# Two operations moved forward in the opening, and the down projection fed, ordered and closed in another way

### What is the reference?

```python
def _L0_cond_ref(Efou, y, weight):
    w = scale * weight[:, :, :, 0] * y[:, None, :]
    dnorm = jax.lax.rsqrt(jnp.sum(w * w, axis=2, keepdims=True) + 1e-08)
    w = w * dnorm
    x = jnp.einsum('boi,bil->bol', w, E)
...
def _L1_ffn_ref(x, clip_x, clip_down, w_gate, w_up, w_down):
    xq = _act_fake_quant(x, clip_x[0])
    gate = jnp.einsum('bsh,ih->bsi', xq, _weight_fake_quant(w_gate))
    up = jnp.einsum('bsh,ih->bsi', xq, _weight_fake_quant(w_up))
    h = _act_fake_quant(jax.nn.silu(gate) * up, clip_down[0])
    return jnp.einsum('bsi,hi->bsh', h, _weight_fake_quant(w_down))
...
x = x + _L0_ffn_ref(_L0_cond_ref(x, cond_1024, ...), ...)
x = x + _L1_ffn_ref(_L1_cond_ref(cond_1024, x, ...), ...)
```

### Which lines change?

In the opening, ScalarE's square root goes ahead of the first high part of x's second half, and `scaled_hi(1)` ahead of the tanh table load; on VectorE `scaled_lo(1)` goes ahead of `mixed_lo(1)`. In the down stage, the list of pieces, its engines and each engine's order are new: VectorE and ScalarE round, and widen all but two pieces, which GpSimd widens after VectorE has rounded its last one. VectorE computes the output scale `dsc` after its pieces instead of after the first. TensorE takes the chunks in the order 2, 5, 0, 3, 4, 1 for the first batch and 5, 2, 3, 0, 4, 1 for the second. Output (1, 1) is scaled by ScalarE into a spare tile and added by GpSimd, and its store stands behind that of (2, 0). Nine matmuls instead of five keep TensorE busy ahead of the down stage.

```diff
@@ -100,11 +100,16 @@
-    pieces = [(0, 0, 0, "dve", "dve"), (0, 0, 1, "dve", "pool"), (0, 1, None, "act", "act"),
-              (0, 2, None, "dve", "pool"), (0, 3, None, "dve", "dve"), (0, 4, None, "act", "act"),
-              (None, IF, None, "act", "pool"),
-              (1, 0, None, "dve", "dve"), (1, 1, None, "dve", "pool"), (1, 2, None, "act", "act"),
-              (1, 3, None, "dve", "pool"), (1, 4, None, "act", "act")]
+    pieces = [(0, 2, None, "dve", "dve"), (None, IF, None, "dve", "dve"), (0, 0, 0, "act", "act"),
+              (0, 3, None, "act", "dve"), (0, 0, 1, "act", "act"), (0, 4, None, "dve", "act"),
+              (0, 1, None, "act", "act"),
+              (1, 2, None, "dve", "act"), (1, 3, None, "dve", "act"), (1, 0, None, "dve", "pool"),
+              (1, 4, None, "dve", "act"), (1, 1, None, "dve", "pool")]
+    chunks = [[2, IF, 0, 3, 4, 1], [IF, 2, 3, 0, 4, 1]]
+
+    def piece(b, i, h=None):
+
+        return next(q for q in pieces if q[:3] == (b, i, h))
     def piece_for(n, i):
@@ -330,6 +335,7 @@
         rounded = {e: sem(f"rounded_{e}") for e in ("dve", "act")}
         hq_ready = {e: sem(f"hq_ready_{e}") for e in ("dve", "act", "pool")}
         yT_ps, yT_ready, stored = sem("yT_ps"), sem("yT_ready"), sem("stored")
+        dsc_ready, scaled_out, yT_pool = sem("dsc_ready"), sem("scaled_out"), sem("yT_pool")
         def blocks(bank):
             return ps[:, bank, :].rearrange("p (c n) -> p c n", c=DC)
@@ -426,17 +432,19 @@
                     sp.dma_start_transpose(wT[:, :, i * P:i * P + m],
                                            w8[k][0:m, i * D:(i + 1) * D]).then_inc(w8_turned, 16)
-            for n in range(NH - 1):
-                for c in range(DC):
-                    sp.wait_ge(yT_ready, n * DC + c + 1)
-                    sp.dma_start(out[n, c], x1T[:, n, c, :]).then_inc(stored, 16)
-            n = NH - 1
-            sp.wait_ge(yT_ready, n * DC + 1)
-            sp.dma_start(out[n, 0], x1T[:, n, 0, :]).then_inc(stored, 16)
+            def store(n, c):
+                sp.dma_start(out[n, c], x1T[:, n, c, :]).then_inc(stored, 16)
+
+            for m, (n, c) in enumerate(((0, 0), (0, 1), (1, 0), (2, 0), (2, 1), (3, 0))):
+                sp.wait_ge(yT_ready, m + 1)
+                store(n, c)
+                if (n, c) == (2, 0):
+                    sp.wait_ge(yT_pool, 1)
+                    store(1, 1)
             for k in range(2):
                 s = slice(k * D, (k + 1) * D)
-                sp.wait_ge(yT_ready, n * DC + 2 + k)
-                sp.dma_start(out[n, 1, :, s], x1T[:, n, 1, s]).then_inc(stored, 16)
+                sp.wait_ge(yT_ready, 7 + k)
+                sp.dma_start(out[NH - 1, DC - 1, :, s], x1T[:, NH - 1, DC - 1, s]).then_inc(stored, 16)
             sp.wait_ge(stored, 16 * (NH * DC + 1))
@@ -494,9 +502,9 @@
             unscaled_hi()
             x0a_hi(0)
             x0a_hi(1)
-            x0b_hi(0)
             act.wait_ge(s2_ready, 1)
             act.activation(col("rt", 0, 4), col("s2", 0, 4), ACT.Sqrt).then_inc(rt_ready, 1)
+            x0b_hi(0)
             x0b_hi(1)
             act.wait_ge(wa1T_ps, 1)
             copy(wa1T[:], blocks(2), wa1T_ready)
@@ -506,8 +514,8 @@
             act.wait_ge(m_ps, 1)
             copy(mh[:], blocks(3), mh_ready)
             x1_hi(1)
+            scaled_hi(1)
             act.activation(col("junk"), ones[:, 0:1], ACT.Tanh)
-            scaled_hi(1)
             mixed_hi(1)
             layer0_out(0)
             mixed_hi(2)
@@ -625,13 +633,32 @@
                 copy(downT[:, :, c * P:(c + 1) * P],
                      ps[:, down_bank[c], :].bitcast(BF16)[:, 0:IC * P].rearrange("p (i n) -> p i n", i=IC), downT_ready)
             act.wait_ge(ih_ready, 1)
-            for q in pieces:
-                if q[3] == "act":
-                    act.activation(piece_of(hi8, hir, q), piece_of(hid, hidr, q), ACT.Copy,
-                                   scale=col("ih")).then_inc(rounded["act"], 1)
-                if q[4] == "act":
-                    act.wait_ge(rounded[q[3]], rounded_upto(q, q[3]))
-                    copy(piece_of(hq, hqr, q), piece_of(hi8, hir, q), hq_ready["act"])
+
+            def quantise(*which):
+                q = piece(*which)
+                act.activation(piece_of(hi8, hir, q), piece_of(hid, hidr, q), ACT.Copy,
+                               scale=col("ih")).then_inc(rounded["act"], 1)
+
+            def widen(*which):
+                q = piece(*which)
+                act.wait_ge(rounded[q[3]], rounded_upto(q, q[3]))
+                copy(piece_of(hq, hqr, q), piece_of(hi8, hir, q), hq_ready["act"])
+
+            quantise(0, 0, 0)
+            quantise(0, 3)
+            widen(0, 0, 0)
+            quantise(0, 0, 1)
+            widen(0, 0, 1)
+            quantise(0, 1)
+            widen(0, 4)
+            widen(0, 1)
+            widen(1, 2)
+            widen(1, 3)
+            widen(1, 4)
+            act.wait_ge(dsc_ready, 1)
+            act.wait_ge(yT_ps, 2 * DC)
+            act.activation(upc[:, 0, 0:HALF], ps[:, 2 * DC - 1, :], ACT.Copy,
+                           scale=col("dsc", DC - 1)).then_inc(scaled_out, 1)
         @block.vector
         def _(dve):
@@ -723,8 +750,8 @@
             scale_rows(1)
             dve.wait_ge(mh_ready, 1)
             low(flat(ml[:]), ps[:, 3, :], flat(mh[:]), ml_ready)
+            scaled_lo(1)
             mixed_lo(1)
-            scaled_lo(1)
             scale_h0()
             layer0_add(0)
             mixed_lo(2)
@@ -1013,19 +1040,33 @@
                 dve.scalar_tensor_tensor(out=t, in0=ps[:, out_bank(n, c, s), s], scalar=col("dsc", c), in1=t,
                                          op0=ALU.mult, op1=ALU.add).then_inc(yT_ready, 1)
-            for q in pieces:
-                if q[3] == "dve":
-                    dve.tensor_scalar(piece_of(hi8, hir, q), piece_of(hid, hidr, q), col("ih"), None,
-                                      ALU.mult).then_inc(rounded["dve"], 1)
-                if q[4] == "dve":
-                    dve.wait_ge(rounded[q[3]], rounded_upto(q, q[3]))
-                    dve.tensor_copy(piece_of(hq, hqr, q), piece_of(hi8, hir, q)).then_inc(hq_ready["dve"], 1)
-                if q == pieces[0]:
-                    link(dve.tensor_scalar(col("dsc", 0, 2), wsc[:, 12:14], col("hs"), None, ALU.mult))
+            def quantise(*which):
+                q = piece(*which)
+                dve.tensor_scalar(piece_of(hi8, hir, q), piece_of(hid, hidr, q), col("ih"), None,
+                                  ALU.mult).then_inc(rounded["dve"], 1)
+
+            def widen(*which):
+                q = piece(*which)
+                dve.wait_ge(rounded[q[3]], rounded_upto(q, q[3]))
+                dve.tensor_copy(piece_of(hq, hqr, q), piece_of(hi8, hir, q)).then_inc(hq_ready["dve"], 1)
+
+            quantise(0, 2)
+            widen(0, 2)
+            quantise(None, IF)
+            widen(None, IF)
+            widen(0, 3)
+            quantise(0, 4)
+            quantise(1, 2)
+            quantise(1, 3)
+            quantise(1, 0)
+            quantise(1, 4)
+            quantise(1, 1)
+            dve.tensor_scalar(col("dsc", 0, 2), wsc[:, 12:14], col("hs"), None, ALU.mult).then_inc(dsc_ready, 1)
+            dve.wait_ge(dsc_ready, 1)
             for n in range(NH):
                 for c in range(DC):
-                    if (n, c) == (NH - 1, DC - 1):
-                        break
+                    if (n, c) in ((1, DC - 1), (NH - 1, DC - 1)):
+                        continue
                     dve.wait_ge(yT_ps, DC * n + c + 1)
                     down_out(n, c)
             for k in range(2):
@@ -1111,10 +1152,18 @@
                 pool.tensor_tensor(hidden(u), upc[:, m % 2, :], sil[:, u % 4, :], ALU.mult).then_inc(hid_pool, 1)
             pool.wait_ge(hid_pool, len(POOL_UNITS))
             pool.wait_ge(ih_ready, 1)
-            for q in pieces:
-                if q[4] == "pool":
-                    pool.wait_ge(rounded[q[3]], rounded_upto(q, q[3]))
-                    pool.tensor_copy(piece_of(hq, hqr, q), piece_of(hi8, hir, q)).then_inc(hq_ready["pool"], 1)
+
+            def widen(*which):
+                q = piece(*which)
+                pool.wait_ge(rounded[q[3]], rounded_upto(q, q[3]))
+                pool.tensor_copy(piece_of(hq, hqr, q), piece_of(hi8, hir, q)).then_inc(hq_ready["pool"], 1)
+
+            pool.wait_ge(rounded["dve"], sum(q[3] == "dve" for q in pieces))
+            widen(1, 0)
+            widen(1, 1)
+            pool.wait_ge(scaled_out, 1)
+            pool.tensor_tensor(x1T[:, 1, DC - 1, :], upc[:, 0, 0:HALF], x1T[:, 1, DC - 1, :],
+                               ALU.add).then_inc(yT_pool, 1)
         @block.tensor
@@ -1505,12 +1554,12 @@
             pe.wait_ge(downT_ready, 1)
             pe.wait_ge(hm_ready, NMAX + 1)
             spread_max(col("hm"), HMAX_BANK).then_inc(hmT_ps, 1)
-            keep_warm(WARM_BANK, 5)
```

(17 more changed lines are left out.)

### What did one profiled run look like?

The page is one execution under the profiler, slowest core; times in us unless marked ns, Lnnn a source line. Parts: engine busy times, 40 slices in busy tenths (PEclk is TensorE's granted clock), DMA queues, the critical chain, the costliest instruction groups (busy, mean ns, idle before and its releaser), DMA issues.

```text
span 210.6 us, 3671 instructions
## 1 busy us (share of the span) xinstructions
PE 200.6 (95%) x1398; PEld 168.4 (80%) x1402; DVE 163.1 (77%) x335; ACT 112.8 (54%) x180; POOL 95.4 (45%) x103
## 2 busy tenths in 40 slices
PE   7989999999999999999999999999999899989694
PEld 2778898889999999999999999999999554434232
DVE  3386788996689478697696886958679699988995
ACT  5288655661347536173181541905418699973970
POOL 3017314430003518059288294693962009673570
PEclk9999999999999999999999999999999999999999
DMA  5999402910000000000101001000000000000028
GB/s 147 356 396 372 178 2 78 324 39 0 3 0 0 3 0 0 3 2 5 33 3 25 9 2 37 3 12 19 3 0 0 2 3 0 2 0 3 0 85 314
DMA packets 12305, 12.96 MB, mean 62 GB/s; under 512 B 3968, under 2 KB 9600, under 8 KB 12288
## 3 DMA queue, kind: packets, MB, share of 16 engines
q1 hardware_dynamic: 12144, 12.72, 18.1%
q10 hardware_dynamic: 144, 0.01, 0.1%
HBM read 9.91 MB, written 2.10 MB: 57 GB/s over the span
## 4 chain that ended last, share of the span: by engine, by line
PE 70%; DVE 18%; ACT 4%; DMA 3%; issue 2%; SPq 1%; POOL 1%; DVEq 0%; ACTq 0%
PE ps L1141 49%; PE ps L1457 9%; DMA xn<-in_x 3%; PE ps L1310 3%; DVE hi L1018 2%; PE ps L1522 2%; PE ps L1125 2%; PE ps L1362 2%; DVE hmax L975 2%; DVE hq L1022 1%; DVE downT L821 1%; DVE ctl L647 1%; ACT xh L451 1%; PE ps L1275 1%; PE ps L1281 1%
## 5 line engine op out<-in xcount | busy, mean ns | idle before, releaser
L542 ACT ACTIVATE prob<-prob 128x512 f32<-128x512 f32 x32 | 19.8, 620 | 35.4 <-DVE prob L844 35.4
L1141 PE MATMUL ps<-xh,x1h 128*128 128x256 f32 x128 | 37.0, 289 | 0.1
L1089 POOL TENSOR_TENSOR ptl<-prob,pth 128x512 fp32r<-128x512 f32 x16 | 20.3, 1296 | 35.4 <-ACT pth L451 35.4
L1141 PE MATMUL ps<-xh,x1l 128*128 128x256 f32 x128 | 36.1, 282 | 0.0
L1141 PE MATMUL ps<-xl,x1h 128*128 128x256 f32 x128 | 36.1, 282 | 0.0
L1141 PE MATMUL ps<-vh,ptl 128*128 128x258 f32 x112 | 31.6, 282 | 0.0
L821 DVE TENSOR_REDUCE downT<-ps 128x256 f32<-128x1024 f32 x16 | 19.4, 1214 | 10.4 <-PE ps L1141 10.4
L1141 PEld LDWEIGHTS ps<-xh,x1h 128*128 128x128 f32 x128 | 24.4, 190 | 0.6 <-DVE xl L802 0.6
L1141 PEld LDWEIGHTS ps<-xl,x1h 128*128 128x128 f32 x128 | 24.4, 191 | 0.0
L1141 PEld LDWEIGHTS ps<-xh,x1l 128*128 128x128 f32 x128 | 24.4, 191 | 0.0
L1089 POOL TENSOR_TENSOR ptl<-prob,xh 128x512 fp32r<-128x512 f32 x13 | 16.5, 1300 | 17.2 <-ACT xh L451 17.2
(11 more groups left out here) (226 smaller groups left out, 554.9 us busy)
## 6 DMA issues: line engine op xcount, KB each, us to landing
xTs<-in_x_turned SPq DMA_DIRECT2D x4, 512.0 KB, 9.1
result<-x1T SPq DMA_DIRECT2D x7, 256.0 KB, 2.1
xn<-in_x SPq DMA_DIRECT2D x4, 256.0 KB, 5.9
xn<-in_x SPq DMA_DIRECT2D x2, 512.0 KB, 7.7
wdn<-in_L_ffn_w_down SPq DMA_DIRECT2D x1, 704.0 KB, 6.3
wgn<-in_L_ffn_w_gate SPq DMA_DIRECT2D x1, 640.0 KB, 4.5
wun<-in_L_ffn_w_up SPq DMA_DIRECT2D x1, 640.0 KB, 5.4
a<-in_L_ffn_aux_weight SPq DMA_DIRECT2D x2, 256.0 KB, 6.1
```

The costliest lines, as they stand in the source:

```text
L542: act.activation(prob[:, 2 * k:2 * k + 2, :], prob[:, 2 * k:2 * k + 2, :], ACT.Exp, scale=ATT_SCALE).then_inc(p_ready, 1)
L1089: pool.tensor_tensor(ptl[:, g % 2, 2 * k:2 * k + 2, :], prob[:, 2 * k:2 * k + 2, :], pth[g % 2][:, 2 * k:2 * k + 2, :].bitcast(F32), ALU.s ...
L1141: last = pe.matmul(dst, a, b, start=(n == 0), stop=(n == len(passes) - 1))
```

### How fast was the old version?

| what | us |
|---|---|
| median of 3 runs (211.73 to 211.93) | 211.78 |
| the profiled execution, its own time | 212.41 |
| its span | 210.6 |
| TensorE busy | 200.6 (95%) |
| VectorE, ScalarE, GpSimd busy | 163.1, 112.8, 95.4 |
| opening, wait for the load of x that the chain of waits shows (to 10.10) | 6.28 |
| down: reciprocal of the maximum done | 194.30 |
| down, VectorE: rounding 1024 columns; widening 1024 columns (GpSimd idle meanwhile) | 0.73; 0.69 |
| down, ScalarE: rounding 1024 columns; widening 1024 columns | 1.13; 1.06 |
| down, GpSimd: widening 1024 columns while VectorE rounds or widens | 1.51 |
| down: last scale and add ends on VectorE | 208.1 |

### What did the forecast say?

Waits ahead of TensorE were taken to bound the opening, the feed of TensorE and VectorE's nine closings the down stage. Sum: 211.78 - 0.95 (opening) - 0.5 (down stage) = 210.3 us, range 209.6 to 211.3.

### What happened to the run time?

The kernel needs nearly the same time, 0.46% less.

The median is 210.84 us (210.64 to 211.23, 7 runs), against 211.78 us (211.42 to 212.30, 7 runs) for the kernel before. The ratio is 0.9954, 95% interval 0.9942 to 0.9966: the change takes off 0.94 us by the medians. The profiled execution took 211.1 us with a span of 209.3. Its partner of before took 212.41, above all seven timed runs of that kernel, so the spans differ by 1.3 us, more than the medians do; a part of what the two traces show apart is not the change's.

The account below looks back on a forecast made before the run.

Parts of the forecast that it names:

- The root waits behind a load that it does not need: Opening: the root, moved forward, is done near 9.2 instead of taken at 10.64; TensorE gains 0.8 us, about 0.5 remaining.
- The second batch's weights wait behind the table load, and TensorE for them: Opening: with high and low parts of these weights made early, TensorE's idle 0.46 us before its start at 21.58 goes.
- The opening's gain reaches the end: After the opening: no load in the chain up to 44 us, then dense TensorE work, so 0.9 to 1.0 us arrives.
- VectorE's chain in the opening would swallow the shift: Opening, a named danger: VectorE's chain of operations takes back the lead; one of the conditions for about 212.4 us.
- VectorE's pieces end near 202.4, and its closings then near 207.5: Down stage: VectorE's eight roundings and three widenings end near 202.4, its last closing near 207.5 instead of 208.1.
- VectorE, relieved of one closing: End of the down stage: with one closing fewer, VectorE ends near 207.5 instead of 208.1.
- The down stage gives 0.5 us: Down stage: TensorE ends near 206.9 instead of 207.6, VectorE near 207.5 instead of 208.1; 0.5 us after allowing for ScalarE.
- The way to the other side: Both stages: dangers in widenings, store queue and VectorE's opening chain give about 212.4 us; slower by over 0.2%, chance 0.08.
- GpSimd's late start: Down stage, a named danger: GpSimd's widenings take 1.5 us each if contending with VectorE, helping hold the last piece past 205.5.
- the store behind GpSimd's closing would hold the queue: End of the down stage, a named danger: the store waiting for GpSimd's closing holds the queue; a condition for about 212.4 us.

### Why the prediction's direction was right and its sum too large

The forecast was 210.3 us (209.6 to 211.3); the kernel takes 210.84. The gain forecast was 1.5 us (about 0.95 in the opening, 0.5 in the down stage), the measured one 0.94 us. The main cause of the measured outcome is the opening: its two moves alone, on the kernel before, took 0.70 us off (ratio 0.9967, 0.9955 to 0.9978, or 0.47 to 0.95 us). The whole new down stage alone took nothing off that can be measured (0.9996, 0.9983 to 1.0010), since one part of it gave back what the others won.

- **The root waits behind a load that it does not need.** Right in its mechanism. After the change the root starts at 9.12, when its operand is there, and with the root alone moved the kernel took 0.34 us less than before (ratio 0.9984, 0.02 to 0.63 us). The step forecast about 0.5 us, which that interval still holds. Its premise, 0.8 us of idle time on TensorE, was read from one execution, in which the load landed at 10.10. In two other executions of the same opening the load landed at 9.74 and 9.18, and TensorE waited for the norms 0.5 us and not at all. The reciprocal at the start of the down stage came at 194.30, 193.96 and 193.41, later by as much as the load. In the first two the chain of waits passes this load; in the third it no longer does, so a still earlier landing would give nothing. The execution that was read took 212.41 us, 0.6 above its kernel's median, which was a sign.
- **The second batch's weights wait behind the table load, and TensorE for them.** Right, 0.46 us forecast. The move brought 0.36 us by the difference of two ratios (root alone 0.9984, both 0.9967), each with an interval of more than 0.2 us to either side. With VectorE's low part alone put back TensorE waited 0.67 us again, and the ratio to the kernel before was 0.9972 instead of 0.9954.
- **What was not foreseen there** is that the low part, moved to where GpSimd is subtracting, takes 2.73 us instead of 0.68. Nothing waits for it at once: the next products of TensorE start without idle time. But it delays VectorE. ScalarE's copy for VectorE's next operation was there near 18.7 (two copies from 18.20 take 1.06 us), and that operation starts only at 19.47. From there the chain of waits runs over VectorE and ScalarE to 42.79, where TensorE waits 0.69 us for VectorE's low parts. So the stretch may cost up to 0.7 us (an estimate from these figures); no run has the low part both early and short, and the price stays open.
- **The opening's gain reaches the end.** Right from 43 us on: from the first product there to the reciprocal of the maximum it was 150.3 us before (43.98 to 194.30) and 150.3 us after (42.79 to 193.10). Ahead of that point some is lost: TensorE was 1.75 us ahead of the trace of before at 36.12 and 1.19 us at 42.79, behind the wait just named. With the two moves of the opening alone the same wait was 0.7 us, and 0.3 us with both moves and the closing back on VectorE; with only the root moved, or with the low part put back, there was none. It is a part of what was named as a danger, that VectorE's chain in the opening would swallow the shift.
- **VectorE's pieces end near 202.4, and its closings then near 207.5.** The mechanism was right, and the feed a little better than forecast (VectorE's pieces ended 7.5 us behind the reciprocal, not 8.1, GpSimd's 9.7, not 10.1): closings begin 7.65 us behind the reciprocal instead of 8.17, and the last one ends 13.17 behind it instead of 13.80, 0.63 us sooner, as forecast. But "VectorE, relieved of one closing" gave nothing of it: with all nine closings on VectorE again, the last ended at the same 13.17.
- **The down stage gives 0.5 us.** This is the step that failed. It took VectorE's last closing for what sets the end. That closing did come 0.63 us sooner, and the end did not: it came 16.2 us behind the reciprocal against 16.3. The end is set by the stores: the result is 2.10 MB and leaves at about 380 GB/s, so it needs 5.5 us of stream. From the first store's issue to the end of the span it is 7.3 to 7.4 us in each of five kernels whose stream is unbroken. (In those five the last closing also lies 2.4 to 2.6 us ahead of the end, so they alone do not tell the two apart; kernels with the closing in the same place, 13.17, and a broken or unbroken stream do.) The new feed brings the first store forward by 0.51 us. But output (1, 1), on its way over ScalarE (0.67 us) and GpSimd (1.27 us), is no longer the fourth to be stored; the fourth is (2, 0), for which VectorE waits 0.48 us, and it is issued 11.0 us behind the reciprocal instead of 10.4. The stream breaks at 204.5, and from the first store to the end it is 7.8 us. 0.5 won, 0.45 lost. With that one closing back on VectorE the new down stage alone took 0.68 us off (ratio 0.9968, 0.9953 to 0.9983), and from the reciprocal to the end it was 15.7 us instead of 16.2.
- **The way to the other side.** One danger named was GpSimd's late start, with widenings slowed by VectorE. It did not come: its two widenings took 2.02 us together, not 1.5 each, while VectorE was closing from PSUM and no longer rounding. Another was that the store behind GpSimd's closing would hold the queue. That place in the queue was the real danger, at 0.45 us instead of enough to turn the sign, though what the stream ran dry on was the store ahead of it.

It stays open whether the change with the closing put back is faster than the change itself by the clock: the ratios are 0.9951 (0.9933 to 0.9969) and 0.9954. The profile has it 0.5 us shorter in the down stage.

### What carries over to other kernels?

Where results are stored at the end, work out how long the bytes need and count from the first store, not from the last computation: an engine relieved at the end gains nothing if its output then comes late for its place in the stream. Before a wait on a load is priced, compare the profiled execution's own time with the median, and look for the same load in another execution. On an engine that takes its operations in the order of the program, one that waits for nothing must not stand behind one that waits for a load. And when an operation is moved forward, look at what it now runs beside: its own length, and who comes behind it, can change.

### What did the runs show of the hardware?

A subtraction of two tiles in SBUF on VectorE (128x512, fp32) took 0.68 us alone and 2.59 to 2.73 us when it was issued while GpSimd subtracted two tiles in SBUF of its own (4.78 us for two of 128x1024). In the change it started at 16.82, inside GpSimd's second subtraction (16.58 to 19.00), and ended at 19.55, 0.55 us after GpSimd's pair had ended at 19.00. GpSimd's pair was no longer for it (4.76 us in the kernel before). VectorE's subtractions that read PSUM, of the same shape, kept 0.6 to 0.7 us each beside GpSimd. The Trainium skill, SBUF — State Buffer, section "Who interferes with whom", says that a VectorE instruction with two inputs in SBUF contends with a GpSimd instruction that reads SBUF, that the ports which the two share are an exclusive lock, and that the order of issue decides who is blocked. The trace agrees: the VectorE operation, issued later, took 2.73 us against 0.68 and ended only behind GpSimd's.

The stream of stores ran at 362 to 403 GB/s in most slices and nearly stopped (7 GB/s in one slice) when one store of nine came late. The issues of the last two stores took 0.55 and 0.65 us in the change, against 0.44 each before; those two stores landed 2.4 and 2.7 us after issue against 2.0 and 2.2. Why the issue itself is longer was not tested.
